# Head outputs by groups of four heads, products of 256 columns, and an output projection one pair later

**Profile.** One profiled execution on the slowest core, in us unless ns is written; L12 is line 12 of the kernel. 1 busy time (PEld: TensorE's weight loads), 2 busy tenths in 40 slices (PEclk: granted clock), 3 DMA queues, 4 the chain that ended last, 5 costly groups with the idle time before them and its releaser, 6 DMA issues.

```text
span 204.4 us, 3864 instructions; the slowest of 8 cores (200.6 to 204.4 us)
## 1 busy us (share of the span) xinstructions
PE 191.3 (94%) x1394; PEld 157.1 (77%) x1394; DVE 134.5 (66%) x237; ACT 104.5 (51%) x295; POOL 83.8 (41%) x114
## 2 busy tenths in 40 slices
PE   7859999998999999799999989999997999999993
PEld 6327777887898888779889887998985677788880
DVE  0053768598866298988989998879875545523321
ACT  2034424456497445535534846794768545644440
POOL 1040122142503045639398579364364660433221
PEclk9999889996999999999999999999999999999999
DMA  5898999991480039009405806205411000000101
GB/s 148 227 260 225 301 325 319 310 328 48 159 303 8 0 103 331 31 0 297 164 3 167 298 2 221 56 5 152 132 44 46 10 3 0 5 0 3 55 0 51
DMA packets 14051, 26.27 MB, mean 129 GB/s; under 512 B 1552, under 2 KB 8208, under 8 KB 13008
## 3 DMA queue, kind: packets, MB, share of 16 engines
q1 hardware_dynamic: 13792, 25.50, 39.1%
q10 hardware_dynamic: 144, 0.26, 0.5%
q0 software_dynamic: 96, 0.26, 0.5%
HBM read 24.24 MB, written 0.52 MB: 121 GB/s over the span
## 4 chain that ended last, share of the span: by engine, by line
PE 64%; DVE 16%; DMA 5%; issue 5%; ACT 4%; POOL 3%; SPq 1%; POOLq 0%; DVEq 0%; ACTq 0%
PE ps L794 20%; PE ps L838 14%; PE ps L919 8%; PE ps L783 7%; DMA m_gu<-in_wqkv 5%; DVE by_sin L562 5%; PE ps L930 4%; PE ps L772 4%; PE ps L827 3%; PE ps L805 3%; DVE wo_lo L603 3%; DVE by_cos L559 2%; DVE wq_lo L579 1%; POOL m_down L411 1%; PE ps L815 1%
## 5 line engine op out<-in xcount | busy, mean ns | idle before, releaser
L363 POOL TENSOR_TENSOR q_rot<-by_cos,by_sin 128x512 f32<-128x512 f32 x16 | 20.6, 1287 | 30.1 <-DVE by_sin L562 28.7
L448 ACT ACTIVATE probs<-ps,neg_max 128x64 f32<-128x64 f32 x64 | 19.2, 315 | 16.7 <-DVE neg_max L598 16.6
L368 POOL TENSOR_TENSOR probs<-probs,row_inv 128x256 f32<-128x256 f32 x16 | 9.8, 612 | 40.9 <-DVE row_inv L615 40.9
L794 PE MATMUL ps<-xr_hi,wq_hi 128*128 128x256 f32 x128 | 23.2, 305 | 3.1 <-DVE by_sin L562 3.1
L919 PEld LDWEIGHTS ps<-c_t,m_gu 128*128 128x128 f16 x352 | 21.2, 98 | 5.1 <-ACT by_cos L543 0.6
L838 PE MATMUL ps<-wo_hi,o_hi 128*128 128x512 f32 x56 | 23.7, 423 | 0.0
L919 PE MATMUL ps<-c_t,m_gu 128*128 128x128 f16 x352 | 22.9, 219 | 0.3 <-ACT by_cos L543 0.3
L794 PEld LDWEIGHTS ps<-xr_hi,wq_hi 128*128 128x128 f32 x128 | 18.5, 200 | 6.1 <-issue 5.8
L579 DVE TENSOR_TENSOR wq_lo<-raw,wq_hi 128x1024 fp32r<-128x1024 f32 x16 | 21.8, 1363 | 1.7 <-ACT wq_hi L478 1.5
L562 DVE SCALAR_TENSOR_TENSOR by_sin<-ps,sin_t 64x512 f32<-64x512 f32 x32 | 22.0, 689 | 0.4
L838 PE MATMUL ps<-wo_hi,o_lo 128*128 128x512 f32 x56 | 22.0, 393 | 0.0
(11 more groups left out here) (111 smaller groups left out, 371.9 us busy)
## 6 DMA issues: line engine op xcount, KB each, us to landing
raw<-in_wqkv SPq DMA_DIRECT2D x7, 1280.0 KB, 11.1
wo<-in_wo SPq DMA_DIRECT2D x8, 1024.0 KB, 6.8
m_gu<-in_wqkv SPq DMA_DIRECT2D x8, 256.0 KB, 8.9
raw<-in_wqkv SPq DMA_DIRECT2D x2, 512.0 KB, 8.2
h_hi<-in_w_gu SPq DMA_DIRECT2D x1, 704.0 KB, 13.9
h_lo<-in_w_gu SPq DMA_DIRECT2D x1, 704.0 KB, 15.8
raw<-tern_d SPq DMA_DIRECT2D x32, 22.0 KB, 1.9
acc<-in_x SPq DMA_DIRECT2D x1, 512.0 KB, 9.1
```

The source lines that it names most:

```text
L363: pool.tensor_tensor(q_rot[n % Q_BUFS][:, :, :, :].rearrange("p b h q -> p h b q"), by_sequence(by_cos[n % 2][:, :, :]), by_sequence(by_si ...
L448: ins = act.activation(probs[n % 2][:, b, :], s_bank(n)[:, b * SEQ:(b + 1) * SEQ], ACT.Exp, bias=neg_max[:, n % 2, b:b + 1], accum_out=row ...
L794: ins = pe.matmul(q_ps[:, j, :], a[:, k, c], b[:, k, :], start=(s == 0), stop=(s == len(steps) - 1))
```

**Starting point.**

| | before |
|---|---|
| median of 3 runs | 204.66 us (203.87 to 205.15) |
| profiled execution, its own time | 206.21 us |
| its span (slowest core; all cores 200.6 to 204.4) | 204.4 us |
| TensorE busy | 191.3 us (94%) |
| VectorE / ScalarE / GpSimd busy | 134.5 / 104.5 / 83.8 us |
| granted TensorE clock, by core | 0.977 to 0.995 |
| chain that ended last | PE 64%, DVE 16%, DMA 5%, issue 5% |

**Task.**

```python
q = (query @ Wq).reshape(nb, q_len, H, D).transpose(0, 2, 1, 3)
k = (key @ Wk).reshape(nb, q_len, KVH, D).transpose(0, 2, 1, 3)
v = (value @ Wv).reshape(nb, q_len, KVH, D).transpose(0, 2, 1, 3)
...
k = jnp.repeat(k, GROUPS, axis=1)      # 4 query heads share one k and v
v = jnp.repeat(v, GROUPS, axis=1)
scores = jnp.einsum('bhqd,bhkd->bhqk', q, k) / jnp.sqrt(jnp.float32(D))
scores = jnp.where(mask == 0, jnp.float32(-1000000000.0), scores)
attn = jax.nn.softmax(scores, axis=-1)
x = jnp.einsum('bhqk,bhkd->bhqd', attn, v)
x = x.transpose(0, 2, 1, 3).reshape(nb, q_len, H * D)
return x @ Wo
```

**Patch.** The head outputs of a whole group (two pairs) are made in one set of four products of 256 columns, where there were two sets of four products of 128. The turned probabilities of both pairs lie side by side in one buffer, and the group's outputs are copied out in one instruction by each of ScalarE and VectorE (for the last group in two, one for each tile). The buffers of the head outputs become two of four heads where there were four of two. In the loop the projection follows by three pairs, not two; the weights of the projection are split one pair later; the list behind the loop is put into another order.

```diff
-        pt = [sb(f"pt{i}", [P, TILES, P], F32) for i in range(2)]
-        o_hi = [sb(f"o_hi{i}", [P, TILES, 2, P], F32R) for i in range(4)]
-        o_lo = [sb(f"o_lo{i}", [P, TILES, 2, P], F32R) for i in range(4)]
+        pt = sb("pt", [P, TILES, 2, P], F32)
+        o_hi = [sb(f"o_hi{i}", [P, TILES, GROUP, P], F32R) for i in range(2)]
+        o_lo = [sb(f"o_lo{i}", [P, TILES, GROUP, P], F32R) for i in range(2)]
...
-            return range(max(n - 1, 0), n) if n < HELD + 1 else (HELD, HELD + 1) if n == HELD + 1 else (HELD + 2,)
+            return range(max(n - 2, 0), n - 1) if n < HELD + 1 else (HELD - 1, HELD) if n == HELD + 1 else (HELD + 1, HELD + 2)
...
             def probs_out(n):
-                at_least(act, pv_done, n - 1)
+                at_least(act, pv_done, n // 2)
                 act.wait_ge(t_done, n + 1)
-                act.activation(pt[n % 2][:, :, :].rearrange("p j r -> p (j r)"), t_ps, ACT.Copy).then_inc(pt_ready, 1)
+                act.activation(pt[:, :, n % 2, :], t_ps.rearrange("p (j r) -> p j r", j=TILES), ACT.Copy).then_inc(pt_ready, 1)
...
+            def outputs(g, tile=None):
+                if not tile:
+                    act.wait_ge(pv_done, g + 1)
+                    o_free(act, g)
+                else:
+                    act.wait_ge(o_ready, g + 1)
+                some = heads_of(tile)
+                act.activation(by_parity(o_hi[g % 2])[:, :, some], pv_out[:, :, some], ACT.Copy).then_inc(o_hi_ready, 1)
...
                 exponentials(n)
-                if n >= 1:
-                    outputs(n - 1)
+                if n % 2 == 0 and n > 0:
+                    outputs(n // 2 - 1)
...
-            outputs(LAST - 1)
             probs_out(LAST)
-            outputs(LAST)
+            for i in range(TILES):
+                outputs(KV_HEADS - 1, i)
...
             for n in range(LAST):
-                if n == LAST - 1:
-                    output_weight_lo(LAST - 1)
                 fill_masked(n)
...
-                if 1 <= n < LAST - 1:
-                    for m in split_in(n):
+                for m in split_in(n):
+                    if m < LAST - 1:
                         output_weight_lo(m)
                 row_inverse(n)
+                if n == LAST - 1:
+                    output_weight_lo(LAST - 1)
...
-                if n >= 1:
-                    outputs_lo(n - 1)
+                if n % 2 == 0 and n > 0:
+                    outputs_lo(n // 2 - 1)
...
-            def head_outputs(n):
-                g = n // 2
-                pe.wait_ge(pt_ready, n + 1)
+            def head_outputs(g):
+                pe.wait_ge(pt_ready, 2 * g + 2)
                 pe.wait_ge(v_ready, TILES if g < V_GROUPS else 2 * TILES)
-                at_least(pe, o_ready, n)
+                at_least(pe, o_ready, g)
                 for j in range(TILES):
                     for e in range(2):
                         r = slice(SEQ * e, SEQ * e + SEQ)
-                        ins = pe.matmul(pv_both[:, e, j * P:(j + 1) * P], v_all[r, j, g * HEAD_DIM:(g + 1) * HEAD_DIM],
-                                        pt[n % 2][r, j, :], start=True, stop=True)
+                        ins = pe.matmul(pv_both[:, e, j * 2 * P:(j + 1) * 2 * P], v_all[r, j, g * HEAD_DIM:(g + 1) * HEAD_DIM],
+                                        pt[r, j, :, :].rearrange("p u r -> p (u r)"), start=True, stop=True)
...
-                if n >= 1:
-                    head_outputs(n - 1)
+                if n % 2 == 0 and n > 0:
+                    head_outputs(n // 2 - 1)
...
-                if n >= 2:
-                    project(n - 2, 0)
-                    if n - 2 < HELD:
-                        project(n - 2, 1)
+                if n >= 3:
+                    for i in range(TILES):
+                        project(n - 3, i)

             scores(LAST - 1)
             scores(LAST)
             turn_probs(LAST - 2)
-            head_outputs(LAST - 2)
+            project(LAST - 4, 0)
+            head_outputs(KV_HEADS - 2)
+            project(LAST - 4, 1)
+            turn_probs(LAST - 1)
             project(LAST - 3, 0)
-            turn_probs(LAST - 1)
+            turn_probs(LAST)
             project(LAST - 2, 0)
-            head_outputs(LAST - 1)
-            turn_probs(LAST)
+            head_outputs(KV_HEADS - 1)
             project(LAST - 3, 1)
-            head_outputs(LAST)
             project(LAST - 1, 0)
             project(LAST, 0)
             project(LAST - 2, 1)
```

More of the change, by code:

```diff
@@ L192, in build @@
         f_sums_ps = ps[:, 3, TOK:TOK + 3]
-        pv_both = ps[:, 4:6, 0:TOK]
+        pv_both = ps[:, 4:6, :]
         y_ps = [ps[:, 6 + i, :] for i in range(TILES)]
@@ L260, in split_in, with o_free, heads_of @@
         def split_in(n):
-            return range(max(n - 1, 0), n) if n < HELD + 1 else (HELD, HELD + 1) if n == HELD + 1 else (HELD + 2,)
-        def o_at(n):
-            return (2 if n in (HELD, HELD + 1) else 0) + n % 2
+            return range(max(n - 2, 0), n - 1) if n < HELD + 1 else (HELD - 1, HELD) if n == HELD + 1 else (HELD + 1, HELD + 2)
         def wo_at(n):
-            return n % 2 if n < HELD else (0, 2, 3, 1)[n - HELD]
-        def o_free(eng, n):
-            at_least(eng, y_pair, n - 1 if n < HELD else 0 if n < HELD + 2 else n - 3)
+            return n % 2 if n < HELD else (2, 0, 3, 1)[n - HELD]
+        def o_free(eng, g):
+            at_least(eng, y_pair, 2 * g - 2)
         def wo_free(eng, n):
-            if n in (HELD + 1, HELD + 2):
-                eng.wait_ge(q_done, n + 2)
-            else:
-                at_least(eng, y_pair, min(n, HELD + 1) - 1)
+            if n in (HELD, HELD + 2):
+                eng.wait_ge(q_done, (n + HELD) // 2 + 3)
+            else:
+                at_least(eng, y_pair, n - 1 if n < HELD else (n + HELD) // 2 - 1)
+        def heads_of(tile):
+            return slice(0, TILES * GROUP) if tile is None else slice(tile * GROUP, (tile + 1) * GROUP)
         def unit(m):
@@ L604, in output_weight_lo, with outputs_lo @@
                                   ALU.subtract).then_inc(wo_ready, 1)
[L606 to L610, removed]
+            def outputs_lo(g, tile=None):
+                o_free(dve, g)
+                dve.wait_ge(o_hi_ready, g + 1 + (tile or 0))
+                some = heads_of(tile)
+                dve.tensor_tensor(by_parity(o_lo[g % 2])[:, :, some], pv_out[:, :, some],
+                                  by_parity(o_hi[g % 2][:, :, :, :].bitcast(F32))[:, :, some], ALU.subtract).then_inc(o_ready, 1)
             def row_inverse(n):
@@ L719, in _ @@
             output_weight_lo(LAST)
-            outputs_lo(LAST - 1)
-            outputs_lo(LAST)
+            for i in range(TILES):
+                outputs_lo(KV_HEADS - 1, i)
             def x_low(i):
@@ L826, in head_outputs @@
                         r = slice(SEQ * e, SEQ * e + SEQ)
-                        ins = pe.matmul(pv_both[:, e, j * P:(j + 1) * P], v_all[r, j, g * HEAD_DIM:(g + 1) * HEAD_DIM],
-                                        pt[n % 2][r, j, :], start=True, stop=True)
+                        ins = pe.matmul(pv_both[:, e, j * 2 * P:(j + 1) * 2 * P], v_all[r, j, g * HEAD_DIM:(g + 1) * HEAD_DIM],
+                                        pt[r, j, :, :].rearrange("p u r -> p (u r)"), start=True, stop=True)
                 ins.then_inc(pv_done, 1)
             def project(n, i):
-                pe.wait_ge(o_ready, n + 1)
+                g, u = divmod(n, 2)
+                pe.wait_ge(o_ready, g + 1 + (i if g == KV_HEADS - 1 else 0))
                 if n == 0:
@@ L837, in project @@
                     for s, (a, b) in enumerate(((o_hi, wo_hi), (o_hi, wo_lo), (o_lo, wo_hi))):
-                        ins = pe.matmul(y_ps[i], a[o_at(n)][:, i, h, :], b[wo_at(n)][:, h, :], start=(n == h == s == 0),
+                        ins = pe.matmul(y_ps[i], a[g % 2][:, i, 2 * u + h, :], b[wo_at(n)][:, h, :], start=(n == h == s == 0),
                                         stop=(n == LAST and h == 1 and s == 2))
```

**Outcome.** Change in run time: +3.2%.

| | before | after |
|---|---|---|
| median of 4 runs each | 204.91 us (203.87 to 205.22) | 211.08 us (210.38 to 213.07) |
| ratio to before (95% interval) | | 1.032 (1.027 to 1.037) |
| profiled execution, its span | 206.21 us, 204.4 us | 211.53 us, 209.6 us |
| TensorE busy | 191.3 us (94%) | 190.8 us (91%) |
| VectorE busy | 134.5 us | 134.4 us |

The change makes the kernel 3.2% slower; a gain of 1.3% was forecast.

What follows compares the result with a forecast made beforehand. The prediction took TensorE, busy 94% of the span, as the bound. Its terms, -3.6 + 1.0 - 1.2 + 1.1 = -2.7 us, rounded down to -2.5, gave 202.2 us, range 200.3 to 204.8.

Steps and rivals of the forecast that it cites:

- the two 64-row halves of a head output's products overlap on TensorE, also at 256 columns: Head-output products: four overlapped records of 0.228 us plus some start-up, 0.95 us a group against 1.30 us.
- The rival of 1.82 us: Head-output products: halves do not overlap at 256 columns, 0.5 us more a group, 208 us; slower by over 1% got 0.13.
- a group saves 0.45 us of TensorE: Head outputs: 0.35 us from the products, about 0.1 us from one entry into another product kind less; eight groups 3.6 us.
- in the stretch where VectorE is nearly full only the gain is lost (1.0 us taken back): Between 80 and 125 us VectorE loses only some 0.15 us a group in copies, so 1.0 us is taken back.
- the sum: Whole kernel: -3.6 + 1.0 - 1.2 + 1.1 = -2.7 us, rounded down to -2.5 us.
- the new order of the work behind the loop comes to near zero: End of the attention: waits of 0.53 and 0.66 us go, new ones of about 0.9 and 0.2 us come.
- the low part of group 6 (forecast 0.9): Behind the loop: group 6's copy of 1024 elements, behind only one projection and a turn, makes a new wait of about 0.9 us.

**Why the prediction was wrong.**

**Main cause.** Putting the copies of both pairs' head outputs into the even pair changes the order in which VectorE and GpSimd start, in the stretch where VectorE has no room. VectorE then idles, TensorE waits for it, and the waits bring TensorE's clock down. With products and copies pair by pair again, and the later projection kept, the kernel took 206.17 us against 205.39 before the change (ratio 1.004, interval 1.000 to 1.008), where the changed one has 1.032. With only the copies pair by pair it took 207.77 us (1.013). So of 3.2%, about 1.9 are the lumped copies. The 0.9 between these two runs are the grouped products together with a wait of 1.1 us behind the loop that only the second has, and the rest, not clear of noise, is the later projection and new order.

The time from the scores of head pair 5 to those of head pair 11, where VectorE is full, parts products and copies better, as it holds nothing of the start and end of the attention (one execution of each kernel, all eight cores):

| head outputs | copies | pairs 5 to 10, us |
|---|---|---|
| by pair (before the change) | by pair | 53.4 to 53.5 |
| by group (the change) | by group | 57.6, one core 56.1 |
| by pair, later projection kept | by pair | 53.0 to 53.1 |
| by group | by pair | 53.5 to 53.9 |
| by pair | by group | 57.1 to 57.2, one core 55.7 |

However the products are made, the group copies cost 3.7 to 4.2 us here, and the grouped products at most 0.9.

**That the two 64-row halves of a head output's products overlap on TensorE, also at 256 columns: right; the size a little off.** A group's set was put at 0.95 us and measured 1.07, against 1.30 for two sets of 128 columns. The rival of 1.82 us (no overlap, 208 us) did not happen; the time was worse than it for another reason. The Trainium skill (TensorE: Matmul & The Clock Gate, Part 3: Packing small matmuls) says that small products placed in different row groups of the array run concurrently; the 1.07 us, well under 1.82, agrees.

**That a group saves 0.45 us of TensorE: right where TensorE is the bound.** Pairs 12 and 13 together fell from 16.71 to 16.28 us. Of these 0.43 us the sets are 0.23, not the 0.35 forecast, and the rest is 0.20, not 0.1.

**That in the stretch where VectorE is nearly full only the gain is lost (1.0 us taken back): this is the step that failed.** It lost 4.2 us there instead. The prediction took VectorE's load as a sum, 0.15 us less a group, so nothing could get worse. But the copies also set the order in which VectorE and GpSimd start. In pairs 5 to 8 GpSimd makes a compare that VectorE's ternary step waits for, while VectorE splits weights. With the copy gone from the odd pair, VectorE's weight split starts 0.44 us before GpSimd's compare instead of 0.15 us after it; the compare takes 3.62 us instead of 2.64, and VectorE, which needs it, idles 2.54 us instead of 0.75 in pairs 6 and 8. Its wait for the compare rose from 3.0 to 5.5 us in a stretch where it has nothing else to spare. With only the copies put back, the compare was 2.64 us again and TensorE's wait in pair 10 fell from 2.25 to 0.6 us (cores with a low clock in pair 6 in both). With group copies and products by pair, one core kept its full clock through this stretch and still took 55.7 us for pairs 5 to 10, 2.6 more than with both by pair: that is VectorE's 2.5 us of new idle time. With two splits in a row ahead of the ternary step the compare was 4.66 us. The Trainium skill (SBUF — State Buffer, Who interferes with whom) says that VectorE and GpSimd share a pair of SBUF ports under an exclusive lock, that a VectorE instruction with two inputs in SBUF contends with a GpSimd one that reads SBUF, and that issue order decides who blocks. The trace agrees on the order, 2.64, 3.62 and 4.66 us; it does not bear out an exclusive lock the other way, since a split that began 0.7 us after the compare took 1.22 us inside it, no longer than the splits that began after its end.

The wait in pair 6 (1.90 us, 0.94 before) has another source, for it stayed at 1.9 us with the copies put back and was 0.94 us on most cores with the products put back. There the step was right: pair 5 is 0.83 us shorter, TensorE comes that much earlier to a VectorE that comes no earlier, and the gain is lost. VectorE's start into this stretch waits for the small product of the feed-forward means in pair 4. With that product moved ahead of the keys and the group's head outputs, VectorE waited 3 us less for it, the whole wait in pair 6 was gone, and the kernel took 208.41 and 209.38 us.

And in pair 4 TensorE now waits 1.63 us, where it did not wait: the later projection takes 3 us out of pair 2, where ScalarE has two sums of 1.4 us each to do, and adds them behind the loop. With products and copies by pair and the later projection kept, a wait of 1.7 us stood in pair 3 instead.

**The clock was not in the sum at all: missed.** The sum had no term for it. The waits of 1.9 us in pair 6 and 2.25 us in pair 10 were followed by stretches at 1.2 GHz that cost 1.5 us each (pair 6: 13.53 us with one, 12.03 without, on two cores of the same execution). The slowest cores were granted 0.967 on the mean, the slowest before 0.984: 3.6 us of the 5.2 us between their spans, if all of it is TensorE's time. With the waits filled by products that change nothing the kernel took 209.16 us (ratio 1.019, not 1.032), and the stretches behind the filled waits were gone on every core. That is less than the clock's share as reckoned, since the filled pairs brought TensorE to a new wait in pair 8, with a new stretch behind it on six of the eight cores; most of the gain was in pair 4. The Trainium skill (TensorE: Matmul & The Clock Gate, Part 1) states that the array's clock is gated to 1.2 GHz when the engine has been idle; the granted clock of 0.59 on the mean of 3.4 us behind the waits in pair 10 agrees.

**That the new order of the work behind the loop comes to near zero: right in size.** On the slowest cores the waits there were 0.53 and 0.66 us before; after, one of 0.5 us for the low part of group 6 (forecast 0.9) and one of 0.3.

Open: whether VectorE's longer wait for the compare alone, without the lumped copies, would give the whole wait in pair 10. The run made to shorten it, with VectorE's ternary step behind its weight splits, put two splits in a row ahead of it: the compare took 4.66 us, and VectorE still idled 2.37 us.

**What to carry to other kernels.**

Before work is merged into every second step of a pipeline, look at what each engine's list does in the step that is emptied: an operation that goes away there may have been what kept two engines' starts in a good order, and what fills the other step stands ahead of whatever else waits there. Where the helping engine is full, a saving on the main engine is worth nothing, and new idle time of the helper is paid in full (2.5 us of it, 2.6 us of time here); there, forecast the waits step by step, and look behind each new wait for a stretch of half clock.

**What was not expected of the hardware.**

- GpSimd's compare of 704 columns took 2.62 to 2.65 us when it began before VectorE's split of 1024 columns, 3.60 to 3.67 us when the split began 0.05 to 0.46 us before it, and 4.66 us with two splits in a row (all eight cores of every kernel here). A split that began 0.15 us after the compare took 1.76 to 1.78 us, one that began 0.7 us after it 1.22 to 1.25 us.
- A stretch at 1.2 GHz can give back part of its cost: on the core that had it in pair 6, TensorE waited 0.16 us in pair 8; on one that had not, 1.47 us, the clock fell there, and pair 8 was 13.09 us instead of 10.08.
- Cores that run one program differ by 5.9 us in span after the change (203.7 to 209.6), and 5.3 us of it goes with the granted clock (0.992 and 0.967).
